# Gate-mixed expert network: the towers with their operands exchanged and half of them by seven block products

**Trace summary.** How to read it: one execution, slowest core, us unless ns; L and a number is a source line. 1 busy time by engine, 2 the same in 40 slices (tenths; PEclk the granted TensorE clock), 3 DMA queues, 4 the chain that set the end, 5 groups by cost and what they waited for, 6 DMA issues and landing times.

```text
span 1617.8 us, 18929 instructions
## 1 busy us (share of the span) xinstructions
PE 1602.4 (99%) x7120; PEld 1326.5 (82%) x7120; DVE 1250.3 (77%) x1640; ACT 798.7 (49%) x885; POOL 1025.9 (63%) x304
## 2 busy tenths in 40 slices
PE   8999999999999999999999999999999999999999
PEld 6888888877888888888888888888888888888887
DVE  7888888988778879887787798776878769666651
ACT  6566656645555555555555565555556323222220
POOL 5678878997876978887768788766778402020000
PEclk9999999999999999999999999999999999999999
DMA  7888988787767654765676557669656795324320
GB/s 261 265 249 260 354 260 269 257 241 264 236 251 254 226 205 160 282 207 188 250 273 219 191 181 260 209 216 296 242 202 190 199 218 142 105 81 114 92 65 2
DMA packets 114716, 341.16 MB, mean 211 GB/s; under 512 B 9408, under 2 KB 77120, under 8 KB 77632
## 3 DMA queue, kind: packets, MB, share of 16 engines
q1 hardware_dynamic: 111472, 320.28, 58.8%
q0 software_dynamic: 2592, 18.88, 6.0%
q10 hardware_dynamic: 560, 0.79, 0.2%
HBM read 273.81 MB, written 71.34 MB: 213 GB/s over the span
## 4 chain that ended last, share of the span: by engine, by line
PE 91%; DVE 3%; issue 2%; POOL 1%; DMA 1%; ACT 1%; DVEq 0%; SPq 0%; ACTq 0%
PE bank_b L817 17%; PE bank_b L819 17%; PE bank_b L821 17%; PE bank_e L817 8%; PE bank_e L819 8%; PE bank_e L821 8%; PE bank_a L817 5%; PE bank_a L819 5%; PE bank_a L821 5%; DVE gated L1067 2%; DMA blocks<-gated 1%; POOL right_low L541 1%; POOL left_low L534 1%; DVE left_low L1009 0%; PE bank_b L879 0%
## 5 line engine op out<-in xcount | busy, mean ns | idle before, releaser
L541 POOL TENSOR_TENSOR right_low<-raw,right_high 128x2048 fp32r<-128x2048 f32 (+1 forms) x231 | 893.9, 3901 | 382.3 <-ACT right_high L620 382.3
L817 PE MATMUL bank_b<-right_high,left_high 128*128 128x512 f32 x1280 | 498.7, 390 | 1.7 <-ACT terms L684 1.5
L819 PE MATMUL bank_b<-right_low,left_high 128*128 128x512 f32 x1280 | 498.0, 389 | 0.0
L821 PE MATMUL bank_b<-right_high,left_low 128*128 128x512 f32 x1280 | 498.0, 389 | 0.0
L620 ACT ACTIVATE right_high<-raw 128x2048 fp32r<-128x2048 f32 (+1 forms) x237 | 399.0, 1701 | 51.8 <-PE bank_e L821 37.7
L817 PEld LDWEIGHTS bank_b<-right_high,left_high 128*128 128x128 f32 x1280 | 240.2, 188 | 52.8 <-ACT terms L684 2.4
L821 PEld LDWEIGHTS bank_b<-right_high,left_low 128*128 128x128 f32 x1280 | 240.2, 188 | 50.0
L819 PEld LDWEIGHTS bank_b<-right_low,left_high 128*128 128x128 f32 x1280 | 240.3, 188 | 49.5
L1067 DVE SCALAR_TENSOR_TENSOR gated<-bank_a,gate,gated 128x512 f32<-128x512 f32 x384 | 257.0, 742 | 3.9 <-ACT bank_a L669 3.2
L817 PE MATMUL bank_e<-right_high,left_high 128*128 128x512 f32 x640 | 249.4, 390 | 1.6 <-issue 1.2
L821 PE MATMUL bank_e<-right_high,left_low 128*128 128x512 f32 x640 | 249.0, 389 | 0.0
(11 more groups left out here) (74 smaller groups left out, 1481.9 us busy)
## 6 DMA issues: line engine op xcount, KB each, us to landing
raw<-spare SPq DMA_DIRECT2D x96, 1024.0 KB, 4.8
raw<-we SPq DMA_DIRECT2D x93, 1024.0 KB, 5.4
blocks<-gated SPq DMA_DIRECT2D x32, 1024.0 KB, 8.7
x_raw<-blocks SPq DMA_DIRECT2D x256, 128.0 KB, 2.8
spare<-x_raw SPq DMA_DIRECT2D x18, 1024.0 KB, 6.3
spare<-raw SPq DMA_DIRECT2D x11, 1024.0 KB, 6.6
raw<-wt SPq DMA_DIRECT2D x32, 256.0 KB, 6.1
raw<-we POOLq DMA_DIRECT2D x7, 1024.0 KB, 8.3
```

Source lines behind the costliest of these rows:

```text
L541: nc.gpsimd.tensor_tensor(right_low[b][:, k, :], slots[slot(m)][:, k, :], right_high[b][:, k, :].bitcast(F32), ALU.subtract).then_inc(low_ ...
L817: nc.tensor.matmul(bank[:, :], lhs_high[:, k, :], right_high[b][:, k, :], start=opens and k == 0, stop=False, skip_group_check=not opens)
L819: nc.tensor.matmul(bank[:, :], lhs_high[:, k, :], right_low[b][:, k, :], start=False, stop=False, skip_group_check=not opens)
L821: last = nc.tensor.matmul(bank[:, :], lhs_low[:, k, :], right_high[b][:, k, :], start=False, stop=k == KQ - 1, skip_group_check=not opens)
```

**Starting point.**

- time, median of 3 (range): 1622.37 us (1622.15 to 1622.62)
- the profiled execution: time, span in the trace: 1619.96 us, 1617.8 us
- TensorE busy over the span: 1602.4 us (99%)
- VectorE / ScalarE / GpSimd busy: 1250.3 us (77%) / 798.7 us (49%) / 1025.9 us (63%)
- instructions: 18929 (7120 matmuls)
- DMA: 341.16 MB, mean 211 GB/s

**Task.**

```python
expert_out = relu(einsum('bd,ehd->bhe', x, We))
gate = softmax(einsum('bd,ted->bet', x, Wg), axis=1)
gated = einsum('bhe,bet->bht', expert_out, gate)
h1 = relu(einsum('bht,tkh->bkt', gated, Wt1))      # the towers
out = einsum('bkt,tk->bt', h1, Wt2)                # (2048, 4)
```

**Patch.** The towers are computed the other way round. `wt1` becomes the left, stationary operand: it is loaded to `x_raw`, summed and split into `left_high`/`left_low` as a chunk of x was. The gated rows become the right, moving operand, loaded as blocks of 128 x 2048 to `raw` and to three free parts of `gated`, and read by the matmul through a view of 32-element pieces. Each task has two units of two chunks each. The first takes its four quarters directly (16 products of 12 matmuls). The second takes seven products of sums of blocks (14 products of 12), with four sums of left blocks, four sums of right blocks and six additions of PSUM banks. So each task has 360 matmuls of 512 columns where it had 384.

The tower width is now on the partitions: a ScalarE relu and a VectorE multiply-add (`head`) accumulate over it, a transpose and a reduction follow for each chunk (`reduce_unit`), and eight small matmuls with a unit matrix and two copies (`fold_results` and the end of the vector block) make the answer after the last task. Of the diff, whole functions that fall away (`load_gt`, `gt_highs`, `gt_lows`, `tower_unit`, the old `head`) are left out, as they stand above. Operands of the next task are prepared during the second unit of a task.

```diff
+TOWER_FIRST = (OF_W12, OF_W22, OF_W11, OF_W21)
+TOWER_PLACE = {W11: FREE1, T3: FREE1, T1: FREE0, W22: FREE2, T2: OF_W12, W21: OF_W22, T4: OF_W22}
+TOWER_RIGHTS = QUARTERS + 7
...
+TOWER_LEFT_ORDER = (A11, A12, A21, A22, S1, S2, S4, S3)
...
+    UNIT_JOBS = (QUARTERS * TILES, PRODUCTS * 2)
+    ALL_UNITS = ALL_STEPS + TASKS * 2
+    SETS = CHUNKS + TASKS
...
-                    t, kh = (m - EXPERT_RIGHTS) // HALVES, (m - EXPERT_RIGHTS) % HALVES
+                    t, n = (m - EXPERT_RIGHTS) // TOWER_RIGHTS, (m - EXPERT_RIGHTS) % TOWER_RIGHTS
+                    if n < QUARTERS:
+                        c, kh = n // 2, n % 2
+                    else:
+                        c, kh = {W11: (2, 0), W21: (2, 1), T1: (3, 0), W22: (3, 1)}[n - QUARTERS]
+                    for i in range(TILES):
+                        sp.wait_ge(gated_out[i], gated_outs(c, 1))
                     for q in range(P // B):
-                        at = t * P + (2 * kh + q // 2) * B
-                        sp.dma_start(flat(raw[b])[q * B:(q + 1) * B, :],
-                                     wt1_rows[at:at + B, q % 2 * KQ * N:(q % 2 + 1) * KQ * N]).then_inc(raw_in[b], 16)
+                        at = t * N + q * P
+                        sp.dma_start(flat(slots[b])[q * B:(q + 1) * B, :].rearrange("r (a n) -> r a n", n=P),
+                                     blocks[c, kh, :, at:at + P].rearrange("(a r) n -> r a n", r=B)
+                                     ).then_inc(raw_in[b], 16)
                     return
...
+            def load_wt1(t):
+                for kh in range(HALVES):
+                    for q in range(P // B):
+                        at = t * P + (2 * kh + q // 2) * B
+                        sp.dma_start(flat(x_raw[kh])[q * B:(q + 1) * B, :],
+                                     wt1_rows[at:at + B, q % 2 * KQ * N:(q % 2 + 1) * KQ * N]).then_inc(x_in[kh], 16)
...
+            def load_sums_blocks(t, j):
+                if t == 0:
+                    sp.wait_ge(gated_out[TOWER_PLACE[j] - FREE0], gated_outs(CHUNKS - 1, 1))
+                else:
+                    wait_low(sp, tower_right(t - 1, QUARTERS + {T1: T1, W22: W22, W11: T3}[j]))
+                    sp.wait_ge(tower_sums_made, tower_sum(t - 1, T2))
+                load(tower_right(t, QUARTERS + j))
+            load_sums_blocks(0, W11)
+            load_sums_blocks(0, T1)
+            load_sums_blocks(0, W22)
+            for t in range(TASKS):
+                wait_low(sp, tower_right(t, 1))
+                load(tower_right(t, QUARTERS + W21))
+                if t + 1 == TASKS:
+                    continue
+                for n in (2, 3):
+                    wait_low(sp, tower_right(t, n))
+                    load(tower_right(t + 1, n))
+                wait_left_low(sp, CHUNKS + t, S3)
+                load_wt1(t + 1)
+                load_sums_blocks(t + 1, T1)
+                wait_low(sp, tower_right(t, QUARTERS + T2))
+                sp.wait_ge(tower_sums_made, tower_sum(t, T4))
+                load(tower_right(t + 1, 0))
+                load_sums_blocks(t + 1, W22)
+                load_sums_blocks(t + 1, W11)
+                wait_low(sp, tower_right(t, QUARTERS + T4))
+                load(tower_right(t + 1, 1))
+            sp.wait_ge(answered, 2)
+            sp.dma_start(out.rearrange("(q r) n -> r q n", r=B), answer.rearrange("r (q n) -> r q n", q=P // B)
+                         ).then_inc(stored, 16)
...
+            def unit_relu(t, k, h):
+                o, i = OF_W21 if k in (C11, C21) else OF_W22, h if k in (C11, C12) else 2 + h
+                act.wait_ge(job_done, first_unit_job(t, o, i))
+                relu_of(unit_banks(t)[k][h])
+            for t in range(TASKS):
+                S, L = unit(t, 1), CHUNKS + t
+                seven = tower_right(t, QUARTERS)
+                right_highs(tower_right(t, 3))
+                left_highs(L, S1)
+                left_highs(L, S2)
+                right_highs(seven + W11)
+                unit_relu(t, C11, 0)
+                unit_relu(t, C11, 1)
+                unit_relu(t, C21, 0)
+                unit_relu(t, C21, 1)
+                left_highs(L, S4)
+                right_highs(seven + W21)
+                right_highs(seven + T1)
+                left_highs(L, S3)
+                unit_relu(t, C12, 0)
+                unit_relu(t, C12, 1)
+                unit_relu(t, C22, 0)
+                unit_relu(t, C22, 1)
+                right_highs(seven + T2)
+                next_task = t + 1 < TASKS
+                copy_p1(S, 0)
+                copy_p1(S, 1)
+                right_highs(seven + T3)
+                if next_task:
+                    left_highs(L + 1, A11)
+                for h in range(2):
+                    act.wait_ge(c11_added, step(S, h))
+                    relu_of(bank_a[h])
+                right_highs(seven + W22)
+                if next_task:
+                    left_highs(L + 1, A12)
...
+            def of_rows(tile, k, turned_rows):
+                if not turned_rows:
+                    return tile[:, k, :]
+                return tile[:, :, :].rearrange("p k n -> p (k n)").rearrange("p (a k r) -> p k a r", k=KQ, r=B)[:, k, :, :]
+            def product(bank, lhs_high, lhs_low, b, opens, waits=None, turned_rows=False):
+                to = bank[:, :].rearrange("p (a r) -> p a r", r=B) if turned_rows else bank[:, :]
                 for k in range(KQ):
                     if waits:
                         waits(k)
-                    nc.tensor.matmul(bank[:, :], lhs_high[:, k, :], right_high[b][:, k, :],
+                    high_part, low_part = (of_rows(tile[b], k, turned_rows) for tile in (right_high, right_low))
+                    nc.tensor.matmul(to, lhs_high[:, k, :], high_part,
                                      start=opens and k == 0, stop=False, skip_group_check=not opens)
-                    nc.tensor.matmul(bank[:, :], lhs_high[:, k, :], right_low[b][:, k, :],
+                    nc.tensor.matmul(to, lhs_high[:, k, :], low_part,
                                      start=False, stop=False, skip_group_check=not opens)
-                    last = nc.tensor.matmul(bank[:, :], lhs_low[:, k, :], right_high[b][:, k, :],
+                    last = nc.tensor.matmul(to, lhs_low[:, k, :], high_part,
                                             start=False, stop=k == KQ - 1, skip_group_check=not opens)
                 return last
 
@@ -924,30 +1074,75 @@
                     pe.wait_ge(c22_added, step(S, h))
                     expert_job(S, 6, h, bank[h], False)
 
...
+            def tower_job(t, j, h, bank, opens_bank):
+                m = tower_right(t, QUARTERS + j)
+                rows = slice(h * P, (h + 1) * P)
+                if h == 0:
+                    wait_low(pe, m)
+                    wait_left_low(pe, CHUNKS + t, j)
+                product(bank, left_high[j][:, :, rows], left_low[j][:, :, rows], m % RING, opens_bank,
+                        turned_rows=True).then_inc(job_done, 1)
+            def first_unit(t):
+                S, L = unit(t, 0), CHUNKS + t
+                for o in range(QUARTERS):
+                    for i in range(TILES):
+                        k, h = ((C11, C21) if o < 2 else (C12, C22))[i // 2], i % 2
+                        j = LEFT_OF_QUARTER[o][i // 2]
+                        m = tower_right(t, o)
+                        if i == 0:
+                            wait_low(pe, m)
+                        if o < 2 and h == 0:
+                            wait_left_low(pe, L, j)
+                        if o in (OF_W11, OF_W12):
+                            if k == C11:
+                                wait_seen(pe, ALL_STEPS - 2 if t == 0 else S - 2, C21 if t == 0 else C22, h)
+                            else:
+                                wait_seen(pe, S - 1, {C21: C22, C12: C12, C22: C21}[k], h)
+                        rows = slice(h * P, (h + 1) * P)
+                        product(unit_banks(t)[k][h], left_high[left_of(j)][:, :, rows], left_low[left_of(j)][:, :, rows],
+                                m % RING, o in (OF_W11, OF_W12), turned_rows=True).then_inc(job_done, 1)
+            def second_unit(t):
+                S, bank = unit(t, 1), v_bank(unit(t, 1))
+                for h in range(2):
+                    wait_seen(pe, S - 1, C11, h)
+                    tower_job(t, 0, h, bank[h], True)
+                for h in range(2):
+                    wait_seen(pe, S - 1, C21, h)
+                    tower_job(t, 1, h, bank_a[h], True)
+                for h in range(2):
+                    wait_seen(pe, S - 1, C12, h)
+                    tower_job(t, 2, h, bank_e[h], True)
+                for h in range(2):
+                    pe.wait_ge(p1_copied, step(S, h))
+                    tower_job(t, 3, h, bank[h], False)
+                for h in range(2):
+                    pe.wait_ge(v_copied, step(S, h))
```

(218 more changed lines are left out.)

173 lines of the change are left out of this document (95 added, 78 removed).

**Forecast.** TensorE was taken to bound the towers: 1622.4 us, less 21.7 for fewer matmuls, plus 4 at the end and 3 of stalls, gave 1607.7 us. The forecast was 1607.5 us, range 1601 to 1623 us.

**Effect.** Run time went up by 4.7%.

The changed kernel took 1699.78 us (median of 4, 1698.27 to 1700.61) against 1622.49 us for the kernel before on the same chip: a ratio of 1.0472, 95% interval 1.0454 to 1.049, so 77 us slower. Its profiled execution has a span of 1697.5 us, 79.7 us more than before.

The account below looks back on a forecast made before the run.

Parts of the forecast that it names:

- 96 matmuls fewer: In the towers, 360 matmuls a task instead of 384, at 0.226 us each, take 21.7 us off TensorE's path.
- VectorE's work: In a tower task, transposes, splits, sums, heads, bank additions and reductions: about 85 us against 81 us of TensorE.
- 3 us of TensorE stalls: In the towers, VectorE hardly keeps up, most of all in the first task; operands made some products ahead: 3 us added.
- the price of one matmul: In the towers, each matmul was counted at the 0.226 us recorded before the change, 81 us for 360.
- the end: Behind the last matmul, relu, multiply-add, transpose, reduction, eight small matmuls, two copies and the store: 4 us more.
- The way to the other side: In the towers, VectorE slowed beside GpSimd bounds a task at some 88 us: about 1632 us in all; slower given 0.12.

**Why the prediction was wrong.**

The forecast was 1607.5 us, faster; the kernel took 1699.8 us, 77 us slower than before. The main cause: the change brings long VectorE operations with two SBUF operands into the towers (sums of blocks, and splits into high and low parts), and where they meet GpSimd's subtractions of low parts, the two engines wait for each other's whole instruction. That falls on a chain of preparation which TensorE waits for in every task. With GpSimd's low parts of the towers cut to 64 columns the changed kernel took 1631.2 us, 68.6 us less; with GpSimd filling those buffers with zeros instead, busy but without reading SBUF, 1638.8 us. Each of the two ran once. Even without the turns the change is no gain: beside the first of them the kernel before took 1620.7 us, beside the second 1622.6 us.

**Right: 96 matmuls fewer are worth 21.7 us.** The trace after has 24 fewer a task. This term is real, and the losses below outweigh it.

**Right in size: VectorE's work.** The estimate was about 85 us a task; the trace has 86.14 us busy in a period of 103.3 us. It was right for a partly wrong reason. With GpSimd nearly idle VectorE was busy 67.54 us in 80, so its own work is less than TensorE's, and some 16 us a task are time blocked by GpSimd. Over the four tasks the left low parts took 76.4 us for 37.0, the fourth sum of right blocks (T4, one VectorE addition of 128x2048) 26.4 for 9.2, and the right low parts on `raw` 26.2 for 18.3, together 64.5 us more.

**Wrong: 3 us of TensorE stalls, "since operands are made some products ahead".** This is the step that failed. The forecast put so little on stalls although it found VectorE's work (85 us) above TensorE's (81 us). TensorE stood still for 59 us in 15 waits of over 1 us. Sums of busy time against 81 us of TensorE say whether an engine keeps up on average; they don't say when one result in a fixed order comes. In each task the sum T4 waits 4.6 us for a GpSimd low part and takes 6.6 us for 2.3. The left low part behind it takes 5.5 us for 1.2, and only then come the `head` instructions that free the PSUM bank `bank_e`: TensorE waits up to 5.5 us there. Later in the task it waits up to 5.3 us for a low part that begins with a transpose at the end of VectorE's list. With both units of a task taken directly, without sums and bank additions and with half of GpSimd's low parts, the waits went: TensorE was busy for 80 us of 80, and the kernel took 1645.1 us.

**Missed: the clock.** The granted clock was 1.00 in all of the towers before. In the kernel after it fell to the lower level, 1.2 GHz, behind these waits (0.95 on average in a period), and 109 matmuls started 0.427 us apart on average: 20.7 us that a sum of waits alone leaves out.

**Missed: the price of one matmul.** The forecast took 0.226 us each also for a moving operand read in 16 pieces of 32 elements. It was 0.2366 us, 14 us over the towers. This term alone takes two thirds of the gain. Read in one piece, which gives another output with the same instructions and waits, it went back to 0.2271 us, yet the changed kernel still took 1698.2 us, because the preparation set the pace; in the kernel with direct units, where TensorE did, the same edit gave 1645.1 to 1630.7 us.

**Right: the end, 4 us forecast, 4.7 measured** (relu, multiply-add, transpose, reduction, eight small matmuls, two copies).

**The way to the other side named the right two engines, but not the size.** It had VectorE slowed beside GpSimd to 88 us a task and 1632 us in all, as if only VectorE's total could bound a task. A task took 103 us with no engine full: VectorE 83% busy, TensorE 88%, GpSimd 40%. The load of `wt1` for the next task, which comes late, has a small share: with that load left out the kernel took 1690.9 us.

What is left open: in the 1631.2 us with GpSimd nearly idle there is still one wait of 6.3 us in the first task, which has more transposes in its first unit (10.2 us in the kernel after); I did not try another order of VectorE's list. The share of waits against clock can't be separated by these runs, since the one follows the other.

**What to carry to other kernels.**

When a change trades matmuls for preparation on other engines, follow one operand in the engines' fixed order up to the matmul that needs it, with each VectorE operation of two SBUF operands priced as if a GpSimd operation that reads SBUF had to end first. That no engine is full proves nothing: here the busiest was at 88%, and a task took 27% more than 360 matmuls at 0.226 us. Price the matmul itself again when its access pattern changes, since 4.4% on 1440 matmuls was worth two thirds of what 96 fewer gave.

**What the runs showed of the hardware.**

- VectorE with two SBUF operands and GpSimd subtracting two SBUF operands exclude each other for a whole instruction: 2.28 us became 6.60, 1.24 became 5.53, and GpSimd's 4.60 became 6.56. The one already under way kept its time: GpSimd's 4.60 us beside the 6.60 that waited for it. Where both began within 0.01 us of each other, VectorE's sum kept its 1.21 us and GpSimd's subtraction took 5.67 in place of 4.5. Transposes of 512 elements (0.71 us), and multiply-adds with one operand in PSUM (0.75 us), kept their time beside GpSimd. No transpose of 2048 elements ran beside it. The Trainium skill, "SBUF — State Buffer", section "Who interferes with whom", has this as an exclusive lock on a shared port, against a GpSimd instruction that reads SBUF and not one that only writes it. The runs agree: the sum T4 took 2.29 us in the middle of GpSimd's zero fills (1.81 us each).
- A moving operand of 16 pieces of 32 float32 elements made a matmul of 512 columns take 0.2366 us for 0.2267, 4.4% more. Read as 512 adjoining elements it fell to 0.2271 us in the changed kernel and to 0.2269 in the one with both units direct.
- In the towers of the kernel after, the granted clock fell to 0.5 ten times, for 3.4 to 10.2 us, within or right behind the ten gaps of 3.3 to 10.2 us between matmul starts, and not behind the five of 1.1 to 2.1 us. A short gap is no safe one: with GpSimd's low parts cut to 64 columns 3.4 us at 0.5 came right behind a gap of 2.1 us, and with direct units and the operand in one piece behind one of 2.4. With direct units and the operand in pieces it stayed at 1.00 until the last matmul of 512 columns.
